# Layer 0's bias moved from TensorE to VectorE and GpSimd, a leaky ReLU in one ScalarE pass, and another order within a step

## The edit

The three rows of the bias are loaded on all partitions and summed once into b and -b. Per step GpSimd adds b to x, VectorE takes max(y0, -b) from PSUM and then adds the two, since max(y, -b) + (x + b) = max(y + b, 0) + x. The two bias matmuls per step go. The leaky ReLU, an Identity pass on ScalarE and a pass on VectorE before, is one Prelu pass on ScalarE. The scores no longer wait for y2's high part; that copy waits for the scores. TensorE, ScalarE, VectorE and GpSimd each get another order of the step.

```diff
@@ TensorE
-            def product(dst, terms, bias=None):
+            def product(dst, terms):
 
                 first = True
-                if bias is not None:
-                    pe.matmul(dst, ones_r[:], bias, start=True, stop=False)
-                    first = False
...
                     last = product(y0_ps[:, g], times(h0T, g, wk, slice(0, D))
-                                   + [(tT_hi[:, g], tT_lo[:, g], y1_hi[:, g], y1_lo[:, g])],
-                                   bk_r[:])
+                                   + [(tT_hi[:, g], tT_lo[:, g], y1_hi[:, g], y1_lo[:, g])])
...
                 mean_k(s, 2, 0)
+                mean_k(s, 2, 1)
                 score_rows(s, -1)
-                mean_k(s, 2, 1)
                 conv2(s, 1, 0)
-                gram(s, -1)
                 weight_rows(s, 2)
                 conv2(s, 1, 1)
                 propagate(s, 0, 0)
                 propagate(s, 0, 1)
+                gram(s, -1)
+                turn_t(s, -1)
+                turn_h0(s, -2)
                 propagate2(s, 1, 0)
                 propagate2(s, 1, 1)
-                turn_t(s, -1)
-                turn_h0(s, -2)
                 conv1(s, 0, 0)
@@ ScalarE
             def y2_part(s, k):
                 if s.on(k):
-                    act.wait_ge(y2_ready, s.n(k))
+                    act.wait_ge(s_done, s.n(k))
                     copy(y2_hi[:], y2_ps).then_inc(y2_hi_done, 1)
 
-            def score_sum(s, k):
+            def leaky_scores(s, k):
                 if s.on(k):
                     act.wait_ge(e_ready, s.n(k))
                     for g in range(G):
-                        last = nc.scalar.activation(z[:, g], e_ps[:, g], ACT.Identity,
-                                                    bias=s_sb[:, g, 1:2])
-                    last.then_inc(z_done, 1)
+                        last = nc.scalar.activation(z_leaky[:, g], e_ps[:, g], ACT.Prelu,
+                                                    bias=s_sb[:, g, 1:2], alpha=SLOPE)
+                    last.then_inc(leaky_done, 1)
...
                 qkv_part(s, 2)
+                norm0(s, -2)
                 y2_part(s, -1)
-                norm0(s, -2)
-                score_sum(s, -1)
                 out_relu(s, 3)
+                leaky_scores(s, -1)
                 score_exp(s, -1)
-                aT_part(s, 1)
                 norm1(s, 0)
                 weight_exp(s, 2)
+                aT_part(s, 1)
                 ph_part(s, 0)
                 gm_part(s, -1)
                 tT_part(s, -1)
                 norm3(s, 2)
+                r_relu(s, 0, 0)
                 r_relu(s, 0, 1)
                 h3T_part(s, 2)
-                r_relu(s, 0, 0)
                 y1_part(s, -1)
                 rT_part(s, 0, 1)
+                rT_part(s, 0, 0)
                 norm2(s, 1)
-                rT_part(s, 0, 0)
@@ VectorE
             def scores(s, k):
                 if s.on(k):
-                    dve.wait_ge(y2_hi_done, s.n(k))
+                    dve.wait_ge(y2_ready, s.n(k))
...
-            def leaky(s, k):
-                if s.on(k):
-                    dve.wait_ge(z_done, s.n(k))
-                    dve.scalar_tensor_tensor(out=z_leaky[:], in0=z[:], scalar=SLOPE, in1=z[:],
-                                             op0=ALU.mult, op1=ALU.max).then_inc(leaky_done, 1)
...
+            def gain1(s, k):
+
+                if s.on(k):
+                    dve.wait_ge(y0_ready, s.n(k))
+                    if not s.past(k + 1):
+                        dve.wait_ge(bk_neg_done, 1)
+                    dve.tensor_tensor(x1_gain[:], y0_ps, bk_neg[:].unsqueeze(1).broadcast_to([N, G, D]), ALU.max)\
+                       .then_inc(x1_gain_done, 1)
+
             def sum1(s, k):
                 if s.on(k):
-                    dve.wait_ge(y0_ready, s.n(k))
+                    dve.wait_ge(x1_gain_done, s.n(k))
+                    dve.wait_ge(xb_done, s.n(k))
                     if s.past(k + 1):
                         dve.wait_ge(x1b_done, s.n(k + 1))
-                    dve.scalar_tensor_tensor(out=x1[:], in0=y0_ps, scalar=0.0,
-                                             in1=x_in[:, s.slot(k, SLOTS)],
-                                             op0=ALU.max, op1=ALU.add).then_inc(x1_done, 1)
+                    dve.tensor_tensor(x1[:], x1_gain[:], xb[:], ALU.add).then_inc(x1_done, 1)
...
                 h0T_rest(s, -1)
-                stats1(s, 0)
                 incidence(s, -1)
                 norm_shift(s, -2, 0)
-                stats0(s, -3)
+                stats1(s, 0)
                 scores(s, -1)
                 edge_sizes(s, -1)
+                stats0(s, -3)
+                weights(s, 2)
+                degrees(s, 2)
+                norm_shift(s, 0, 1)
                 y2_rest(s, -1)
-                weights(s, 2)
-                leaky(s, -1)
-                norm_shift(s, 0, 1)
-                degrees(s, 2)
+                weight_max(s, 2)
                 alphas(s, -1)
-                weight_max(s, 2)
                 row_sums(s, -1)
-                node_sizes(s, -1)
                 yp_whole(s, 1)
...
                 stats3(s, 2)
-                tT_rest(s, -1)
+                node_sizes(s, -1)
                 sum2(s, 1)
                 norm_shift(s, 2, 3)
+                tT_rest(s, -1)
                 r_scaled(s, 0, 0)
                 r_scaled(s, 0, 1)
                 stats2(s, 1)
                 h3T_rest(s, 2)
+                norm_shift(s, 1, 2)
                 y1_rest(s, -1)
-                norm_shift(s, 1, 2)
+                rT_rest(s, 0, 0)
                 rT_rest(s, 0, 1)
+                zb_rest(s, 2)
                 aT_rest(s, 1)
-                rT_rest(s, 0, 0)
-                zb_rest(s, 2)
                 h2T_rest(s, 1)
+                gain1(s, -1)
                 sum1(s, -1)
@@ GpSimd
+            def residual0(s, k):
+                if s.on(k):
+                    pool.wait_ge(pair_loaded[s.slot(k, SLOTS)], s.loads(k))
+                    if not s.past(k + 1):
+                        pool.wait_ge(bk_rows_done, 1)
+                    if s.past(k + 1):
+                        pool.wait_ge(x1_done, s.n(k + 1))
+                    pool.tensor_tensor(xb[:], x_in[:, s.slot(k, SLOTS)], bk_rows[:].unsqueeze(1).broadcast_to([N, G, D]),
+                                       ALU.add).then_inc(xb_done, 1)
...
+                r_inverse_std(s, 1)
+                inverse_std(s, 0, 1)
                 scaled_incidence(s, -1)
-                inverse_std(s, 0, 1)
-                r_inverse_std(s, 1)
                 sum4(s, 3)
                 transition(s, -1)
                 inverse_std(s, 2, 3)
                 times_degree(s, 2)
+                residual0(s, -1)
                 inverse_std(s, 1, 2)
+                r_mean(s, 0, 1)
                 residual1(s, 0)
                 inverse_std(s, -3, 0)
-                r_mean(s, 0, 1)
                 r_mean(s, 0, 0)
```

More of the change, by code:

```diff
@@ L59, in build_program @@
         ident = sb("ident", [N, N])
-        ones_r = sb("ones_r", [N, N], F32R)
         eps_ln = sb("eps_ln", [N, G])
@@ L72, in build_program @@
         bw_all = sb("bw_all", [N, D])
-        bk_f = sb("bk_f", [N, D])
-        bk_r = sb("bk_r", [N, D], F32R)
+        bk_f = sb("bk_f", [N, HOPS, D])
+        bk_two = sb("bk_two", [N, D])
+        bk_rows = sb("bk_rows", [N, D])
+        bk_neg = sb("bk_neg", [N, D])
         b1_rows = sb("b1_rows", [N, HID])
@@ L118, in build_program @@
         y1_hi, y1_lo = split("y1", [N, G, D])
-        z = sb("z", [N, G, N])
         z_leaky = sb("z_leaky", [N, G, N])
@@ L126, in build_program @@
         trans = sb("trans", [N, G, N])
+        xb = sb("xb", [N, G, D])
+        x1_gain = sb("x1_gain", [N, G, D])
         x1 = sb("x1", [N, G, D])
@@ L203, in build_program @@
         wqkv_loaded, w3_loaded, bias_loaded = sem("wqkv_loaded"), sem("w3_loaded"), sem("bias_loaded")
+        bk_loaded, bk_two_done, bk_rows_done, bk_neg_done = (
+            sem("bk_loaded"), sem("bk_two_done"), sem("bk_rows_done"), sem("bk_neg_done"))
         u_ready, u_copied, kappa_ready = sem("u_ready"), sem("u_copied"), sem("kappa_ready")
@@ L207, in build_program @@
         w2_mean_ready, w2_centred = sem("w2_mean_ready"), sem("w2_centred")
-        WK, BK, W1, W2, WQKV, W3 = range(1, 7)
+        WK, W1, W2, WQKV, W3 = range(1, 6)
         pair_loaded = [sem(f"pair_loaded{k}") for k in range(SLOTS)]
@@ L235, in build_program @@
         s_done = sem("s_done")
-        e_ready, z_done, leaky_done, exp_done = sem("e_ready"), sem("z_done"), sem("leaky_done"), sem("exp_done")
+        e_ready, leaky_done, exp_done = sem("e_ready"), sem("leaky_done"), sem("exp_done")
         alpha_done, row_sum_done, row_inv_done = sem("alpha_done"), sem("row_sum_done"), sem("row_inv_done")
@@ L239, in build_program @@
         y1_ready, y1_hi_done, y1_done = sem("y1_ready"), sem("y1_hi_done"), sem("y1_done")
```

(41 more changed lines are left out.)

## The program it belongs to

```python
h = jnp.maximum(_layernorm(x, axis=-1), 0.0)
Xw = h @ Wv + bv
e = leaky_relu((Xw @ aw[:d, 0])[:, None, :] + (Xw @ aw[d:, 0])[:, :, None] + ab, negative_slope=0.2)
alpha = A * exp(e)
transition = alpha / (sum(alpha, -1) + 1e-12)
H, Xk = 0, h
for k in range(3):
    H = H + Xk @ Wk[k] + bk[k]
    Xk = einsum('bij,bjd->bid', transition, Xk)
x = x + relu(H)
# layer 1: two hypergraph convolutions with a ReLU and a layer norm between them
# layer 2: a softmax over nodes times a value projection
# layer 3: a mean over neighbours, a product with [x, mean], ReLU
```

## Where the time went without the edit

| what | before |
|---|---|
| median of 3 runs | 1614.91 us |
| the profiled execution, its span | 1614.86 us, 1612.9 us |
| TensorE matmul, weight load | 1519.2 us (94%), 1435.5 us (89%) |
| VectorE, ScalarE, GpSimd | 1306.5 us (81%), 1065.2 us (66%), 643.9 us (40%) |
| chain that ended last | TensorE 80%, VectorE 11%, issue 5%, GpSimd 2%, ScalarE 1% |
| TensorE's granted clock, mean | 0.984 of full speed |

### Profiler output for the unedited kernel

How to read it: one execution, slowest core, us unless ns; L and a number is a source line. 1 busy time by engine, 2 the same in 40 slices (tenths; PEclk the granted TensorE clock), 3 DMA queues, 4 the chain that set the end, 5 groups by cost and what they waited for, 6 DMA issues and landing times.

```text
span 1612.9 us, 33335 instructions
## 1 busy us (share of the span) xinstructions
PE 1519.2 (94%) x11164; PEld 1435.5 (89%) x11164; DVE 1306.5 (81%) x4495; ACT 1065.2 (66%) x2695; POOL 643.9 (40%) x1164
## 2 busy tenths in 40 slices
PE   3699999999999999999999999999999999999985
PEld 3589999999999999999999999999999999999874
DVE  3588888888888888888888888888888888888762
ACT  2456767676676676767667667676766767676652
POOL 1234434344343444434434344443443434344331
PEclk9799999999999999999999999999999999999995
DMA  3101110110111011011011101101101110110000
GB/s 140 34 28 36 47 40 30 47 40 31 47 42 42 34 47 40 31 47 40 31 47 42 43 33 47 40 31 47 40 32 46 47 41 30 47 40 21 21 14 14
DMA packets 29258, 64.41 MB, mean 40 GB/s; under 512 B 3360, under 2 KB 11808, under 8 KB 29088
## 3 DMA queue, kind: packets, MB, share of 16 engines
q1 hardware_dynamic: 29088, 62.28, 11.2%
HBM read 45.49 MB, written 16.78 MB: 39 GB/s over the span
## 4 chain that ended last, share of the span: by engine, by line
PE 80%; DVE 11%; issue 5%; POOL 2%; ACT 1%; DMA 0%; POOLq 0%; SPq 0%; DVEq 0%; ACTq 0%
PE psum L342 21%; PE psum L344 20%; PE psum L343 20%; PE psum L376 8%; PE psum L494 4%; DVE yp L1018 3%; DVE row_sum L968 3%; PE psum L397 2%; DVE w_nmax L1058 2%; PE psum L518 1%; PE psum L339 1%; PE psum L429 1%; PE psum L528 1%; PE psum L405 1%; DVE node_w L916 1%
## 5 line engine op out<-in xcount | busy, mean ns | idle before, releaser
L342 PE MATMUL psum<-wk_hi,h0T_hi 128*128 128x256 f32 (+1 forms) x768 | 223.1, 290 | 12.7 <-DVE h0T_lo L809 12.6
L1158 POOL TENSOR_TENSOR var_eps<-moments,eps_ln 128x2 f32<-128x2 f32 x256 | 61.1, 239 | 414.9 <-DVE moments L861 414.9
L1194 POOL TENSOR_TENSOR binc<-inc_t,edge_inv 128x256 f32<-128x256 f32 x64 | 39.4, 615 | 451.6 <-DVE edge_inv L908 451.6
L344 PE MATMUL psum<-wk_hi,h0T_lo 128*128 128x256 f32 (+1 forms) x768 | 219.0, 285 | 0.0
L343 PE MATMUL psum<-wk_lo,h0T_hi 128*128 128x256 f32 (+1 forms) x768 | 218.4, 284 | 0.0
L1163 POOL TENSOR_TENSOR rstd<-var_eps,minus_half 128x2 f32<-128x2 f32 x256 | 177.9, 695 | 20.1 <-POOL var_eps L1158 0.2
L626 ACT ACTIVATE normed<-x,shift,rstd_deg 128x256 f32<-128x256 f32 x128 | 70.1, 595 | 171.4 <-DVE shift L870 171.4
L342 PEld LDWEIGHTS psum<-wk_hi,h0T_hi 128*128 128x128 f32 x768 | 147.4, 192 | 16.9 <-DVE h0T_lo L809 13.6
L626 ACT ACTIVATE normed<-x,shift,rstd 128x256 f32<-128x256 f32 x256 | 140.4, 602 | 28.2 <-DVE shift L870 28.2
L342 PE MATMUL psum<-w_hi,h3T_hi 128*128 128x256 f32 x512 | 151.4, 296 | 7.1 <-DVE zb_lo L812 4.3
L342 PE MATMUL psum<-w_hi,rT_hi 128*128 128x256 f32 x512 | 155.4, 304 | 0.0
(11 more groups left out here) (154 smaller groups left out, 5278.8 us busy)
## 6 DMA issues: line engine op xcount, KB each, us to landing
pair_in<-in_pairs SPq DMA_DIRECT2D x64, 512.0 KB, 3.6
out_x<-x SPq DMA_DIRECT2D x64, 256.0 KB, 2.0
aT_late<-in_pairs SPq DMA_DIRECT2D x64, 128.0 KB, 3.5
x<-in_w SPq DMA_DIRECT2D x2, 512.0 KB, 9.3
wk_f<-in_wk SPq DMA_DIRECT2D x1, 770.0 KB, 6.8
w_f<-in_w SPq DMA_DIRECT2D x1, 512.0 KB, 8.4
v_sb<-in_wqkv SPq DMA_DIRECT2D x1, 384.0 KB, 9.5
wv<-in_wv SPq DMA_DIRECT2D x1, 256.0 KB, 3.6
```

The source lines that it names most:

```text
L342: pe.matmul(dst, lh, rh, start=first, stop=False)
L344: last = pe.matmul(dst, ll, rh, start=False, stop=n == len(terms) - 1)
L1158: pool.tensor_tensor(var_eps[layer][:], moments[layer][:, :, 1], eps_ln[:], ALU.add)\
```

## Measured

Run time went up by 2.3%.

The changed kernel took 1651.35 us (median of 4 runs, 1648.14 to 1653.67) against 1614.68 us for the kernel before: the ratio is 1.0227, with a 95% interval of 1.0208 to 1.0245. The change made it slower by about 37 us.

What follows compares the result with a forecast made beforehand. TensorE was taken to bound the steady part, 94% busy. From 1614.9 us, 15 for bias matmuls and 27.6 for the yp wait came off, giving 1572; about 10 was given back: 1582 us, range 1566 to 1606.

Steps and rivals of the forecast that it cites:

- The bias matmuls: TensorE's queue: each of the two removed per step occupies about 0.12 us; 128 of them give about 15 us.
- TensorE's wait for yp: Second propagation, once per step: 27.6 us over 61 times, to go behind the Gram product and transposes moved ahead.
- the sum: Forecast arithmetic: 1614.9 - 15 - 27.6 = 1572 us, then about 10 us given back, 1582 us.
- The transposes: Two groups on TensorE, up to 0.8 us; trans was ready before, so moving them should mostly cost no new wait.
- 16 us of busy time: VectorE: x1 in two instructions less the 0.43 us leaky pass, about 0.25 us a step, mostly in its idle fifth.
- The hint: VectorE: an SBUF-only subtraction half the size of x1's second instruction takes 1.1 us; that instruction may stretch likewise.
- A late first-layer norm and a late h3T: TensorE arrives some 0.6 us earlier per step, so both will sometimes come late; about 10 us given back.
- the strongest way to slower: x1 0.7 us later, h3T_hi two ReLUs later: TensorE waits 0.8 us more per step, 51 us, near 1623; slower 0.08.

## Afterwards

### Why the prediction was wrong

The forecast was 1582 us, the measured time 1651.35 us. The main cause is that in the changed kernel three tiny VectorE instructions a step, the shifts of the norms (128x2 elements), start together with a long add on GpSimd and are blocked until it ends: 1.14 to 1.30 us in place of 0.16 us. With GpSimd's three adds made to wait for the shifts, and nothing else altered, the kernel took 1543.08 us, 108 us less and 4.4% below the kernel before.

The largest single one is the collision of the new add x + b with layer 3's shift. With this add alone made to wait, the kernel took 1590.16 us, 61 us less; with the other two made to wait and this one left free, it took 1601.67 us, 59 us more than with all three. It hurts so much because the rest of the transposed transition matrix (`tT_lo`) now stands behind that shift on VectorE, and TensorE waits for it in every step, 48.1 us as the profile counts it.

Point by point:

- The bias matmuls were said to give about 15 us. They left TensorE as forecast. Against the kernel with all three waits, the start times of matmuls in one step show about 0.25 us a step for the two of them, 16 us over 64 steps.
- TensorE's wait for yp, 27.6 us, was said to vanish behind the transposes moved ahead of it. It did: 1.0 us was left. The size was too small. In the kernel before, the eight matmuls of the first propagation and the wait took 1.48 us from start to start; with all three waits the eight take 0.89 us. That is 0.59 us a step, 38 us, since a matmul's drawn duration reaches into the wait behind it. A wait of about 0.16 us a step for `ph_lo`, the rest of the first propagation's result, went as well, 10 us, and had no term in the sum. Together these are 64 us of the 72 by which the kernel with all three waits is faster than the kernel before; the other 8 us are not assigned.
- The transposes were said to find the transition matrix ready. They did: TensorE waited 0.9 us for it in all.
- VectorE was said to gain 16 us of busy time, mostly in its idle fifth. This is the step that failed: it gained 124.5 us (1306.5 to 1431.0), and TensorE waited for it. The term itself came out, about 17 us for x1 in two instructions less the leaky pass. The sum put all other instructions at nothing, and there the shifts gained 197 us, while `aT_lo` (the rest of the transposed adjacency, which layer 3 uses) and `row_sum` (the 128x2 row sums of alpha) went down by 45 and 40 us. The sum took VectorE's durations from the kernel before as if they belonged to the instructions. For these three they depend on what GpSimd does at that moment, and the new order and the new add changed that.
- The hint was read and not followed: a subtraction of half x1's size, `aT_lo`, took 1.1 us, and the forecast said only that the new x1 might stretch likewise. It didn't stretch (0.69 us), while that subtraction fell to 0.415 us, since GpSimd was no longer at work beside it.
- A late first-layer norm and a late h3T (layer 3's transposed input) were to cost about 10 us, and the strongest way to slower was x1 0.7 us later with h3T behind both ReLUs, near 1623 us. That rival had the direction right and the mechanism wrong: TensorE waited 2.2 us for that norm and 2.8 us for h3T, against 1.6 and 2.8 us before. The longer x1 is no cause of the loss: with the bias moved alone in the old order the kernel took 1666.83 us, and 1610.72 us when the new add waited for layer 3's shift, with x1 still in two instructions.

Shown by runs is that the collisions cost 108 us in this order and the new add's 56 us in the old one. Why the bias move in the old order, without its collision, saves 3.4 us and not 15 is read from its trace and not tested by a run: with the two matmuls gone TensorE comes sooner to layer 3's product, and its weight loads wait there for `zb_lo` from VectorE 64 times, 16.2 us in all, against 4 times and 5.4 us in the kernel before.

### What to carry to other kernels

Before an instruction with two SBUF operands is moved on VectorE, or an add is given to GpSimd, look at what the other engine executes at that moment: here a two-element instruction that met a 1.28 us add on GpSimd took 1.14 to 1.30 us. Look for it in mean durations that don't fit the size (here 1.1 us for 128x2), since the profile books the blocking as busy time. Where one engine's order makes the two meet in every step, a wait that lets the short instruction go first can be worth more than the work that was saved: three such waits gave 108 us, and the two bias matmuls about 16.

### What was not expected of the hardware

In a step of the changed kernel the three blocked shifts end within 0.02 us of GpSimd's adds, and an instruction of 128x512 with one operand in PSUM, beside the same kind of add, kept its duration (0.68 us). So in these rows the operands' place counts, and not the size of VectorE's work. What GpSimd does counts too: beside a GpSimd instruction of 128x2 that is drawn at 0.69 us, a VectorE instruction with two SBUF operands kept its 0.27 us. Whether the size or the kind of GpSimd's instruction decides is not shown. `row_sum`, which reads a single SBUF operand of 128x2, was drawn out too, to 801 ns on average in the kernel before, where it ended with GpSimd's final sum (815.03 and 815.01 in the step below), and took 170 ns in the changed kernel, where nothing ran beside it.

```profile
813.71 1.30 POOL L1220 TENSOR_TENSOR x<-x_relu,x 128x512 f32<-128x512 f32 x1
...
814.18 0.85 DVE L968 TENSOR_SCALAR row_sum<-row_sum 128x2 f32<-128x2 f32 x1
```
